# A two-layer graph network on one core: the split of the gathered rows in layer 1 gets six slots, a copy in PSUM, and a bias in three bfloat16 rows

## The chip, the core and the metric

One Trainium2 chip, one of its cores. The time is device microseconds (us) of one execution of the whole program. Inside the core five engines run their own instruction streams and meet at semaphores: PE (matrix), DVE (vector), ACT (scalar), POOL (GpSimd, here the issuer of the gathers) and SP (sync, here an issuer of plain transfers and a relay of semaphores). SBUF is the working memory with 128 partitions, PSUM is the memory that matmuls write.

## The reference, cut to what matters

There are 6250 nodes of 512 features and 100000 edges, sorted by their destination `dst`. Layer 0 is an attention layer. Layer 1 is a mean over the incoming edges of a node, two linear maps, a bias and a layer norm:

```python
h = jnp.maximum(_layernorm(x), 0.0)
x = x + _L0_gnn_ref(h, edge_attr_8, src, dst, ...)        # attention over edges, 8 heads
h = jnp.maximum(_layernorm(x), 0.0)
# layer 1
neigh_sum = segment_sum(h[src], dst, num_segments=n)
neigh_mean = neigh_sum / maximum(deg, 1.0)[:, None]
y = h @ W_self.T + neigh_mean @ W_neigh.T + bias
mu, var = mean(y), mean((y - mu) ** 2)
x = x + ((y - mu) * rsqrt(var + 1e-5)) * gamma + beta
```

The destinations are drawn as 6250 times the square of a uniform number, so the first nodes have many edges and the last ones few.

## The kernel before, in words

**Edges.** The sorted edges are cut into columns of 128, two columns make a *pair*, and there are 392 pairs. A *node tile* is 128 consecutive nodes, 49 in all (`NT`). A node tile uses the pairs from `lo` to `hi`; `bounds` reads both from a small table. The pair `lo` is shared with the tile before. Tile 0 walks over 56 pairs, tile 1 over 23, tile 2 over 18, and the last tiles over 3 to 5.

**Sum over edges.** In both layers POOL gathers the rows of a pair's 256 source nodes with two indirect transfers (`gathers`, L656) into a ring of 8 pairs, `g_ring` (`RING`, 1024 floats wide per pair). DVE writes a one-hot matrix per column (L1445: is the edge's destination node m of this tile?), and PE multiplies it with the gathered rows and accumulates in a PSUM bank of the tile (`ps[0]` or `ps[1]`). The one-hot of the pair `lo` is made early (`hot_first`, buffers `ohr_first`), those of the others by `hot_rest` into one buffer per column (`ohr_rest`), so a one-hot waits until PE has used the one before it.

**Layer 1 and its split.** PE multiplies in the format fp32r, which keeps fewer bits than float32. So every gathered pair is split: ACT writes a rounded part `hi_r` (`split`, L828, one instruction over 1024 columns), DVE subtracts it from the gathered pair and writes the rest `lo_r` (`new_pair1`, L1676, one instruction over 1024 columns), and PE adds both parts (`add1`, L1095, four matmuls a pair). Both have 3 slots (`WORK`). Two pairs are split ahead of the loops; then ACT and DVE each fill pair `u+1` in the step of pair `u`. ACT waits with `slot_free` until the tile's first pair and pair `u-2` are multiplied. After its split ACT also copies the source indices of pair `u+8` for POOL (`stage`, L728).

**What orders a pair.** A gather lands, SP counts it (L574) and raises `in1`; ACT splits and raises `hi1`; DVE subtracts and raises `lo1`; PE multiplies. POOL reuses a place of the ring when `lo1` says that the subtraction of eight pairs before is done.

**What orders a tile.** PE's `tile1(d)` runs: the first pair of tile d; `own1` of tile d-2 (bias L1128, eight-fold matmul L1130); the second pair; half of `neighbours1` of tile d-2 (L1139); the third pair; the other half; the transposes of tile d-1 (L1116, L1121); and the remaining pairs one after the other. The bias is a matmul of a row of ones with the bias row in float32. Meanwhile ACT and DVE do the layer norm of older tiles (`between1`).

**Weights of layer 1.** SP loads `ws`, `wn` and the rows of bias, gamma and beta after it has relayed all gathers of layer 0. They lie in `scan`, whose last reader of layer 0's preparation is PE's L1049.

Of the kernel before, what the change touches and what calls it, by code (L numbers as in the profile page):

```python
# [13 lines left out]
F32 = mybir.dt.float32  # L14
F32R = mybir.dt.float32r
# [30 lines left out]
RING = 8  # L46
WEIGHED, WORK = 5, 3
ACT_HEADS = 4
AHEAD = 2
GW = 2 * DIM  # L50
# [22 lines left out]
def gnn_kernel(nc, x, src, dst, dist, w0t, b0, att_src, att_dst, wst, wnt, bias, gamma, beta, out):  # L73
# [17 lines left out]
    with ctx:  # L91
# [19 lines left out]

        src_e = sb("src_e", [P, TILES + 2 * (RING + 1)], I32)
        src_g = sb("src_g", [P, TILES], I32)
# [55 lines left out]
        with nc.sbuf_tensor("msg", [P, WEIGHED * GW], F32) as msg:  # L169
            pass  # L170
        hi_r = sb("hi_r", [P, WORK * GW], F32R)
        lo_r = sb("lo_r", [P, WORK * GW], F32R)
# [4 lines left out]
        ps = [ctx.enter_context(nc.psum_tensor(f"bank{b}", [P, 512], F32)) for b in range(8)]  # L177


        below = hn[0][0:64, 0:PAIRS]  # L180
        src_c = ex_buf[0:ROWS, 0:ROW_EDGES].bitcast(I32)
        dst_c = ex_buf[0:ROWS, ROW_EDGES:2 * ROW_EDGES].bitcast(I32)
# [36 lines left out]
        row_bias, row_gamma, row_beta = (scan[:, (2 * KC + q) * DIM:(2 * KC + q + 1) * DIM] for q in range(3))  # L219
        ones_r = cont[:, :]  # L220
        ex3 = ex_buf[:, :].rearrange("p (t h) -> p t h", h=EW)
# [180 lines left out]

        def slot_free(eng, firsts, u, done_f, done_b):

            wait(eng, done_f, firsts)
            wait(eng, done_b, u)

        def load_row(eng, row, of, signal):
# [4 lines left out]
        def _(sp):  # L413
# [262 lines left out]
        def _(act):  # L676
# [227 lines left out]
        def _(pe):  # L904
# [278 lines left out]
        def _(dve):  # L1183
# [564 lines left out]
```

## Time and profile before

| what | value |
|---|---|
| median of 3 runs | 3315.97 us (3302.5 to 3319.96) |
| the profiled execution | 3318.13 us |
| span of its trace (first to last instruction) | 3316.3 us |
| granted TensorE clock, mean | 0.884 |
| busy share of the span | PE 82%, POOL 70%, DVE 65%, ACT 40% |
| matmul of layer 1's first pair starts | 1989.59 us |

The profiled execution lies 2 us above the median, and its trace starts and ends within 2 us of its own time. All spans below are microseconds from the start of the trace. PEclk is the TensorE clock as a share of full speed: 1.00 is 2.4 GHz, 0.50 is 1.2 GHz.

### The profile page before, as it was taken

Reading aid. Unit: us, or ns where it says so; the run is one execution under the profiler, and the core shown is the slowest. Engines: PE = TensorE matmul, PEld = TensorE weight load, DVE = VectorE, ACT = ScalarE, POOL = GpSimd, SP = SyncE. Lnnn points to the kernel's source line nnn. Section 1 sums busy time; section 2 is a strip of 40 time slices with the busy share of each in tenths; the row PEclk is TensorE's granted clock in tenths of the full one; section 3 lists DMA queues with packets and bytes.
Section 4 is the critical chain, followed back from the end, with each engine's and each line's share of the span. In section 5 each row is a group of like instructions: output and inputs, shape, how many; then the busy total and the mean of one; then the engine's idle time right before and its main releaser. Section 6 shows DMA issues by size and latency. Waiting matters only on the chain.

```text
span 3316.3 us, 69830 instructions
## 1 busy us (share of the span) xinstructions
PE 2734.7 (82%) x11615; PEld 1538.8 (46%) x11616; DVE 2160.7 (65%) x4390; ACT 1319.3 (40%) x3738; POOL 2308.8 (70%) x2074
## 2 busy tenths in 40 slices
PE   6887999871499999999999966677788888888997
PEld 2434776550255555555555433334444444444443
DVE  7786665454766666666666765556667777666665
ACT  2330000001345555555666653334444454444443
POOL 3556777775477777777777648887878877766561
PEclk9997998775699999999999985557788999989898
DMA  4553443320367777777777766566666677656552
GB/s 116 136 148 91 118 120 95 77 47 6 111 197 203 214 216 221 229 230 233 239 240 231 228 217 172 170 172 180 187 203 200 201 213 218 201 177 191 165 176 90
DMA packets 237136, 570.23 MB, mean 172 GB/s; under 512 B 69163, under 2 KB 69164, under 8 KB 236970
## 3 DMA queue, kind: packets, MB, share of 16 engines
q0 software_dynamic: 137984, 412.77, 44.4%
q10 hardware_dynamic: 65538, 132.16, 12.1%
q1 hardware_dynamic: 33576, 24.88, 2.7%
q8 instruction: 12, 0.20, 0.0%
q14 instruction: 26, 0.21, 0.0%
HBM read 515.71 MB, written 52.54 MB: 171 GB/s over the span
## 4 chain that ended last, share of the span: by engine, by line
PE 40%; issue 19%; POOL 13%; DVE 11%; DMA 9%; DVEq 3%; ACT 2%; ACTq 1%; POOLq 0%; SPq 0%
PE bank L1095 11%; PE bank L1059 11%; POOL es_r L637 9%; PE bank L1130 7%; DMA g_ring<-h_tab,idx_ring 6%; PE bank L1139 5%; POOL g_ring L656 4%; PE bank L1128 2%; PE bank L958 2%; DVE st L1204 1%; PE bank L1061 1%; DMA xt<-x 1%; DVE lo_r L1676 1%; DVE ohr_rest L1445 1%; DVE hn L1628 1%
## 5 line engine op out<-in xcount | busy, mean ns | idle before, releaser
L656 POOL DMA_INDIRECT g_ring<-h_tab,idx_ring x1568 | 1771.7, 1130 | 672.2 <-issue 406.1
L1059 PE MATMUL bank<-msg,oh_rest 128*128 x1560 | 855.2, 637 | 69.8 <-DVE oh_rest L1445 53.8
L828 ACT ACTIVATE hi_r<-g_ring (+1 forms) x392 | 414.3, 1058 | 624.7 <-PE bank L1095 325.9
L1676 DVE TENSOR_TENSOR lo_r<-g_ring,hi_r (+1 forms) x392 | 480.2, 1225 | 199.4 <-ACT hi_r L828 180.6
L1095 PE MATMUL bank<-hi_r,ohr_rest 128*128 x780 | 424.5, 544 | 188.2 <-DVE ohr_rest L1445 187.9
L751 ACT ACTIVATE msg<-g_ring,coef (+1 forms) x1572 | 418.2, 336 | 284.4 <-SPq L562 164.8
L637 POOL DMA_INDIRECT es_r<-es_tab,st_i x392 | 408.1, 1041 | 131.1 <-issue 128.1
L1061 PEld LDWEIGHTS bank<-ex_buf,oh_rest 128*128 128x128 f32 x1560 | 296.4, 190 | 373.2 <-issue 373.2
L1599 DVE TENSOR_TENSOR msg<-g_ring,coef (+1 forms) x393 | 377.6, 961 | 134.6 <-SPq L562 84.9
L1445 DVE TENSOR_SCALAR oh_rest<-iod,dst_e 128x128 f32<-128x128 f32 x780 | 237.9, 314 | 213.1 <-PE bank L1061 180.6
L1445 DVE TENSOR_SCALAR ohr_rest<-iod,dst_e 128x128 fp32r<-128x128 f32 x780 | 213.6, 296 | 238.5 <-PE bank L1095 216.3
L1095 PE MATMUL bank<-lo_r,ohr_rest 128*128 x780 | 352.1, 451 | 0.0
L1095 PEld LDWEIGHTS bank<-hi_r,ohr_rest 128*128 128x128 f32 x780 | 169.5, 217 | 367.0 <-issue 345.4
L1007 PE MATMUL bank<-es,g_ring 128*128 128x200 bf16 x2352 | 302.0, 271 | 0.0
L1059 PEld LDWEIGHTS bank<-msg,oh_rest 128*128 128x128 f32 x1560 | 235.1, 190 | 85.9 <-issue 85.1
L1130 PE MATMUL bank<-scan,hT 128*128 128x512 f32 x392 | 230.7, 743 | 0.0
L1061 PE MATMUL bank<-ex_buf,oh_rest 128*128 x1560 | 222.6, 215 | 0.0
L723 ACT COPY ex_buf<-edf 128x512 f32<-128x512 f32 (+1 forms) x13 | 8.2, 633 | 535.8 <-DVE edf L1518 535.8
L1007 PEld LDWEIGHTS bank<-es,g_ring 128*128 128x128 bf16 x2352 | 197.7, 104 | 47.5 <-issue 11.8
L728 ACT COPY idx_ring<-src_e (+1 forms) x800 | 145.6, 184 | 137.9 <-DVE scan L1533 49.1
L1095 PEld LDWEIGHTS bank<-lo_r,ohr_rest 128*128 128x128 f32 x780 | 174.6, 224 | 43.9 <-issue 22.5
L958 PE MATMUL bank<-g_ring,hT 128*128 128x512 f32 x392 | 183.7, 614 | 0.0
(187 smaller groups left out, 2820.1 us busy)
## 6 DMA issues: line engine op xcount, KB each, us to landing
ex_buf<-node_tab ACTq DMA_DIRECT2D x49, 512.0 KB
g_ring<-h_tab,idx_ring POOLq DMA_INDIRECT x1568, 3.8
xt<-x ACTq DMA_DIRECT2D x94, 256.0 KB, 3.7
h_tab<-ho SPq DMA_DIRECT2D x49, 256.0 KB, 2.9
ex_buf<-low_rows ACTq DMA_DIRECT2D x49, 256.0 KB
x_tab<-hn ACTq DMA_DIRECT2D x49, 256.0 KB, 4.2
h_tab<-ho ACTq DMA_DIRECT2D x49, 256.0 KB
ho<-h_tab ACTq DMA_DIRECT2D x49, 256.0 KB, 4.2
```

The lines of the kernel that those rows point to most:

```text
L637: pool.indirect_dma_start(es_r[k][:, c * HEADS:(c + 1) * HEADS], None, es_tab, bass.IndirectOffsetOnAxis(ap=st_i[k][:, c:c + 1], axis=0)). ...
L656: pool.indirect_dma_start(g_ring[:, k * GW + t * DIM:k * GW + (t + 1) * DIM], None, table, bass.IndirectOffsetOnAxis(ap=idx_ring[:, 2 * m ...
L751: last = act.activation(msg[:, bass.ds((u % WEIGHED) * GW + col, HEAD_DIM)], g_ring[:, bass.ds((u % RING) * GW + col, HEAD_DIM)], ACT.Copy ...
L828: act.activation(ring(hi_r, u, WORK, GW), ring(g_ring, u, RING, GW), ACT.Copy).then_inc(hi1, 1)
L1007: last = mm(o, ohv[k][q][:, edges], es3[:, (3 * q + m) * SPREAD:(3 * q + m + 1) * SPREAD], start=False, stop=(q == 1 and m == 2), skip_gro ...
L1059: mm(ps[k][:, :], one_hot[:, :], msg[:, bass.ds((u % WEIGHED) * GW + t * DIM, DIM)], start=start, stop=True, skip_group_check=True)
L1061: return mm(ps[2 + k][:, 0:EW], one_hot[:, :], ex_buf[:, bass.ds((2 * u + t) * EW, EW)], start=start, stop=True, skip_group_check=True)
L1095: last = mm(ps[k][:, :], one_hot[:, :], part[:, bass.ds((u % WORK) * GW + t * DIM, DIM)], start=start and part is hi_r, stop=True, skip_gr ...
L1130: last = mm(ps[6 + k][:, :], hT[k][:, c * P:(c + 1) * P], ws[:, c * DIM:(c + 1) * DIM], start=False, stop=False)
L1445: return ts(o, iod[k][:, :], dst_e[:, bass.ds(2 * u + t, 1)], None, ALU.is_equal)
L1599: tt(msg[:, bass.ds((u % WEIGHED) * GW, heads * HEAD_DIM)].rearrange("p (a e) -> p a e", e=HEAD_DIM), g_ring[:, bass.ds((u % RING) * GW, h ...
L1676: tt(ring(lo_r, u, WORK, GW), ring(g_ring, u, RING, GW), ring(hi_r, u, WORK, GW).bitcast(F32), ALU.subtract).then_inc(lo1, 1)
```

## The change

1. The split parts move from 3 slots of their own to 6 slots (`SPLIT`) that lie over `ex_buf` and `coef`, which only layer 0 reads. Three pairs are split ahead of the loops, then ACT and DVE fill pair `u+2` in the step of pair `u` (`EARLY`). ACT's wait `slot_free` becomes a wait for the pair five before the one that it fills.
2. ACT writes the rounded part of the pair's second column twice: into `hi_r`, and once more, 512 columns, into one of two places of a PSUM bank pair (`hi_p`). DVE subtracts in two instructions of 512 columns; the second reads the rounded part from PSUM.
3. The bias becomes three bfloat16 rows whose sum is the float32 row. They lie on partitions 0, 32 and 64 of a 96-row tile, and one bfloat16 matmul adds them. DVE builds them at the start of layer 1.
4. SP loads layer 1's weights and rows when PE has finished L1049, before it relays layer 0's gathers.

```diff
-            with sp.Fori(0, PAIRS // RING) as i:            # relay of layer 0's gathers
...
-            sp.sem_inc(in0, AHEAD - 1)
-
+            sp.wait_ge(t_bt, -(-TPC // 4))
             sp.dma_start(ws..., wst...).then_inc(s_w1, 16)
...
+            with sp.Fori(0, PAIRS // RING) as i:
+                for k in range(RING):
+                    sp.wait_ge(g_in[k], 32 * (i + 1))
+                    sp.sem_inc(in0, 1)
+            sp.sem_inc(in0, AHEAD - 1)
...
             def split(u):
                 act.wait_ge(in1, u + 1)
-                act.activation(ring(hi_r, u, WORK, GW), ring(g_ring, u, RING, GW), ACT.Copy).then_inc(hi1, 1)
+                act.activation(ring(hi_r, u, SPLIT, GW), ring(g_ring, u, RING, GW), ACT.Copy)
+                if from_tile(u, 2):
+                    act.wait_ge(lo1, u - 1)
+                act.activation(hi_p[:, bass.ds((u % 2) * DIM, DIM)].bitcast(F32R),
+                               g_ring[:, bass.ds((u % RING) * GW + DIM, DIM)], ACT.Copy).then_inc(hi1, 1)
                 stage(u + RING, idx1)

             def new_pair1(d, u):
-                slot_free(act, d + 1, u, done_f1, done_b1)
+                act.wait_ge(done_b1, u - SPLIT + 1 + WORK)
                 split(u)
...
-                mm(ps[6 + k][:, :], ones_r, row_bias[0:1, :], start=True, stop=False)
+                mm(ps[6 + k][:, :], ones_b, bias_b, start=True, stop=False)
...
             def new_pair1(u):
                 dve.wait_ge(hi1, u + 1)
-                tt(ring(lo_r, u, WORK, GW), ring(g_ring, u, RING, GW), ring(hi_r, u, WORK, GW).bitcast(F32),
-                   ALU.subtract).then_inc(lo1, 1)
+                slot, raw = (u % SPLIT) * GW, (u % RING) * GW
+                tt(lo_r[:, bass.ds(slot, DIM)], g_ring[:, bass.ds(raw, DIM)],
+                   hi_r[:, bass.ds(slot, DIM)].bitcast(F32), ALU.subtract)
+                tt(lo_r[:, bass.ds(slot + DIM, DIM)], g_ring[:, bass.ds(raw + DIM, DIM)],
+                   hi_p[:, bass.ds((u % 2) * DIM, DIM)], ALU.subtract).then_inc(lo1, 1)
...
-            dve.memset(ones_r, 1.0).then_inc(m_one, 1)
-            for u in range(2):
+            dve.wait_ge(s_w1, 80)
+            dve.memset(bias_b, 0.0).then_inc(m_one, 1)
+            dve.memset(ones_b, 0.0).then_inc(m_one, 1)
+            dve.wait_ge(m_one, 2)
+            for m in range(3):
+                copy(part_b, rest_f if m else row_bias[:, :]).then_inc(m_one, 1)
+                dve.wait_ge(m_one, 4 * m + 3)
+                tt(rest_f, rest_f if m else row_bias[:, :], part_b, ALU.subtract).then_inc(m_one, 1)
+                copy(bias_b[32 * m:32 * m + 1, :], part_b[32 * m:32 * m + 1, :]).then_inc(m_one, 1)
+                dve.memset(ones_b[32 * m:32 * m + 1, :], 1.0).then_inc(m_one, 1)
+                dve.wait_ge(m_one, 4 * m + 6)
+            for u in range(EARLY + 1):
                 new_pair1(u)
```

In the loops the calls `new_pair1(u + 1)` of ACT and DVE become `new_pair1(u + EARLY)`, with `EARLY` 2. SP raises `in1` once more at its end (`EARLY - 1`) for the last pair's look ahead.

## Rows read from the trace of the kernel before

**Rows 1.** Windows: us; busy (count) PE, PEld, DVE, ACT, POOL; PEclk; DMA share; GB/s

```profile
1989.59:2231.32 241.73, 163.03 (x332) 92.95 (x333) 129.60 (x243) 91.29 (x161) 193.87 (x158) 0.53 0.60 170
2231.32:2555.98 324.66, 256.66 (x700) 137.42 (x699) 210.08 (x402) 143.72 (x256) 259.48 (x214) 0.82 0.66 191
2555.98:2715.54 159.56, 135.60 (x418) 72.90 (x419) 117.61 (x227) 78.69 (x142) 127.78 (x105) 0.95 0.69 206
2715.54:3272.53 556.99, 500.31 (x1497) 264.49 (x1497) 376.57 (x748) 248.37 (x449) 358.63 (x301) 0.92 0.61 186
```

**Rows 2.** Waits of POOL, 2800 to 3316: us, times, longest

```profile
POOL g_ring L656 <- DVE lo_r L1676: 95.2, 31, 5.7
```

**Rows 3.** Timeline of tile 0: start, duration in us, engine, line, [idle before]

```profile
2100.64 1.23 DVE L1676 TENSOR_TENSOR lo_r<-g_ring,hi_r  x1 [1.53 <-ACT hi_r L828]
2101.10 1.59 POOL L656 DMA_INDIRECT g_ring<-h_tab,idx_ring  x1 [0.30 <-issue]
2101.79 0.48 DVE L1445 TENSOR_SCALAR ohr_rest<-iod,dst_e 128x128 fp32r<-128x128 f32 x2
...
2105.28 1.06 ACT L828 ACTIVATE hi_r<-g_ring  x1 [1.87 <-SPq L574]
...
2106.72 1.23 DVE L1676 TENSOR_TENSOR lo_r<-g_ring,hi_r  x1 [1.39 <-ACT hi_r L828]
```

**Rows 4.** Timeline of the end of layer 0's preparation

```profile
870.60 0.68 DVE L1585 TENSOR_TENSOR ex_buf<-ex_buf,bank 128x512 f32<-128x512 f32 x1
870.82 0.95 POOL L656 DMA_INDIRECT g_ring<-h_tab,idx_ring  x1 [0.30 <-issue]
...
878.53 0.33 PE L1049 MATMUL bank<-ident,scan 128*128 128x128 f32 x1 [0.54 <-DVE ex_buf L1585]
...
881.36 2.75 DVE L1599 TENSOR_TENSOR msg<-g_ring,coef 128x768 f32<-128x768 f32 x3
```

**Rows 5.** Groups by shape, 2800 to 3270 us: count | busy us, mean ns | idle before

```profile
L1676 DVE TENSOR_TENSOR lo_r<-g_ring,hi_r x122 | 149.4, 1225 | 8.9 <-issue 2.6
L828 ACT ACTIVATE hi_r<-g_ring x122 | 128.6, 1057 | 197.3 <-PE bank L1095 170.2 <-SPq L574 25.6
...
L1445 DVE TENSOR_SCALAR ohr_rest<-iod,dst_e 128x128 fp32r<-128x128 f32 x244 | 69.9, 300 | 137.6 <-PE bank L1095 126.5 <-issue 9.6
...
L1685 DVE TENSOR_TENSOR yo<-yo,scan 128x512 f32<-128x512 f32 x25 | 16.9, 674 | 0.0
...
L839 ACT COPY hT<-bank 128x512 f32<-128x512 f32 x26 | 15.1, 579 | 0.0
```

**Rows 6.** PE's timeline of tile 31, with five pairs after its first

```profile
2970.73 0.49 PE L1095 MATMUL bank<-hi_r,ohr_first 128*128 x1 [0.65 <-issue]
...
2971.86 1.12 PE L1128 MATMUL bank<-scan,cont 1*128 1x512 f32 x2
2972.91 3.70 PE L1130 MATMUL bank<-scan,hT 128*128 128x512 f32 x8
...
2984.00 0.50 PE L1095 MATMUL bank<-hi_r,ohr_rest 128*128 x1 [0.31 <-DVE ohr_rest L1445]
...
2985.94 0.49 PE L1095 MATMUL bank<-hi_r,ohr_rest 128*128 x1 [0.74 <-DVE ohr_rest L1445]
...
2988.25 0.49 PE L1095 MATMUL bank<-hi_r,ohr_first 128*128 x1 [1.12 <-issue]
```

**Rows 7.** PE's timeline, first matmuls of tiles 18 and 19

```profile
2715.54 0.49 PE L1095 MATMUL bank<-hi_r,ohr_first 128*128 x1 [1.12 <-DVE lo_r L1676]
...
2734.10 0.50 PE L1095 MATMUL bank<-hi_r,ohr_first 128*128 x1 [0.63 <-DVE lo_r L1676]
```

**Rows 8.** Timeline at the end of layer 0 and between the layers

```profile
1952.51 0.40 SPq L565 DMA_DIRECT2D scan<-wst  x1
...
1954.62 0.44 SPq L409 DMA_DIRECT2D scan<-beta  x1
...
1984.51 1.23 DVE L1676 TENSOR_TENSOR lo_r<-g_ring,hi_r 128x1024 fp32r<-128x1024 f32 x1 [9.60 <-ACT hi_r L828]
```

More of the change, by code:

```diff
@@ L46 @@
 RING = 8
-WEIGHED, WORK = 5, 3
+WEIGHED, WORK, SPLIT = 5, 3, 6
 ACT_HEADS = 4
-AHEAD = 2
+AHEAD, EARLY = 2, 2
 GW = 2 * DIM
@@ L110, in gnn_kernel @@
         row_ad = sb("row_ad", [P, DIM])
-        src_e = sb("src_e", [P, TILES + 2 * (RING + 1)], I32)
+        src_e = sb("src_e", [P, TILES + 2 * (RING + EARLY)], I32)
         src_g = sb("src_g", [P, TILES], I32)
@@ L170, in gnn_kernel @@
             pass
-        hi_r = sb("hi_r", [P, WORK * GW], F32R)
-        lo_r = sb("lo_r", [P, WORK * GW], F32R)
+        past_msg = sb("past_msg", [P, 2 * WORK * GW])
         mT = [sb(f"mT{k}", [P, DIM]) for k in range(2)]
@@ L175, in gnn_kernel @@
         g_ring = sb("g_ring", [P, RING * GW])
-        ps = [ctx.enter_context(nc.psum_tensor(f"bank{b}", [P, 512], F32)) for b in range(8)]
+        banks = [ctx.enter_context(nc.psum_tensor(f"banks{b}", [P, 1024], F32)) for b in range(4)]
+        ps = [banks[b // 2][:, b % 2 * 512:(b % 2 + 1) * 512] for b in range(8)]
+        hi_p = banks[1]
         below = hn[0][0:64, 0:PAIRS]
+        hi_r = ex_buf[:, 0:SPLIT * GW].bitcast(F32R)
+        lo_r = coef[:, 0:SPLIT * GW].bitcast(F32R)
         src_c = ex_buf[0:ROWS, 0:ROW_EDGES].bitcast(I32)
@@ L219, in gnn_kernel @@
         row_bias, row_gamma, row_beta = (scan[:, (2 * KC + q) * DIM:(2 * KC + q + 1) * DIM] for q in range(3))
-        ones_r = cont[:, :]
+        spare = 2 * KC * DIM + 3 * DIM
+        bias_b = scan[0:96, spare:spare + DIM // 2].bitcast(BF16)
+        ones_b = scan[0:96, spare + DIM // 2:spare + DIM // 2 + P // 2].bitcast(BF16)
         ex3 = ex_buf[:, :].rearrange("p (t h) -> p t h", h=EW)
@@ L401, in tile_done @@
             eng.wait_ge(done_b, lo + WORK)
-        def slot_free(eng, firsts, u, done_f, done_b):
-            wait(eng, done_f, firsts)
-            wait(eng, done_b, u)
         def load_row(eng, row, of, signal):
@@ L556, in _ @@
             move(TPC - 1, 0, TPC // 2)
-            with sp.Fori(0, PAIRS // RING) as i:
-                for k in range(RING):
-                    sp.wait_ge(g_in[k], 32 * (i + 1))
-                    sp.sem_inc(in0, 1)
-            sp.sem_inc(in0, AHEAD - 1)
+            sp.wait_ge(t_bt, -(-TPC // 4))
             sp.dma_start(ws.rearrange("p (k n) -> p k n", k=KC),
@@ L1085, in _ @@
             node_tiles(pe, tile0, 4)
-            pe.wait_ge(m_one, 1)
+            pe.wait_ge(m_one, 14)
             pe.sem_inc(done_a1, 1)
@@ L1094, in add1 @@
                 for part in (hi_r, lo_r):
-                    last = mm(ps[k][:, :], one_hot[:, :], part[:, bass.ds((u % WORK) * GW + t * DIM, DIM)],
+                    last = mm(ps[k][:, :], one_hot[:, :], part[:, bass.ds((u % SPLIT) * GW + t * DIM, DIM)],
                               start=start and part is hi_r, stop=True, skip_group_check=True)
@@ L1707, in body @@
                     hots(u)
-                    new_pair1(u + 1)
+                    new_pair1(u + EARLY)
                 def between():
@@ L1715, in between @@
                         hot_first(1, d + 1, hi, 1 - k, ohr_first, hot_f1, done_f1)
-                second_then_rest(dve, lo, hi, hots, between, body, after=lambda u: new_pair1(u + 1))
-            dve.memset(ones_r, 1.0).then_inc(m_one, 1)
-            for u in range(2):
+                second_then_rest(dve, lo, hi, hots, between, body, after=lambda u: new_pair1(u + EARLY))
+            part_b, rest_f = ex_buf[:, 6 * GW:6 * GW + DIM // 2].bitcast(BF16), ex_buf[:, 6 * GW + DIM // 2:6 * GW + DIM // 2 + DIM]
+            dve.wait_ge(s_w1, 80)
[9 more added lines that the diff above has]
+                dve.wait_ge(m_one, 4 * m + 6)
+            for u in range(EARLY + 1):
                 new_pair1(u)
```

3 lines of the change are left out of this document (2 added, 1 removed).

## The prediction

> **What bounds the kernel now.** The change touches layer 1, the last 1330 us, so I read the page only to see that no engine is full there, and then cut that stretch at the starts of node tiles 0, 2, 11 and 18 and read the windows [rows 1]. A pair is two gathers, so half of POOL's count is the pairs. Stretch A (tiles 0 and 1): 241.73 us for 79 pairs, 3.06 us a pair. B (tiles 2 to 10): 324.66 us for 107 pairs, 3.03. C (tiles 11 to 17): 159.56 us for 52.5 pairs, 3.04. D (tiles 18 to 47): 556.99 us for 150.5 pairs, 3.70. Three stretches with tiles of 56 down to 7 pairs keep one pace per pair, POOL is busy 80% of each, and in A the clock is at 0.53, so that PE can't be short of time there. Only in D does POOL wait for anybody: in the waits, DVE's subtraction holds it 95.2 us [rows 2]. So A, B and C go at POOL's issue, D at PE and the engines that feed it.
>
> Why is the pace 3.03? In the timeline of tile 0 [rows 3] a gather takes 1.59 us although others take 0.95 [rows 4], with 0.30 between two. Two of them at their shortest make 2 × (0.95 + 0.30) = 2.50 us a pair. The long one started at 2101.10, inside the subtraction that ran from 2100.64 to 2101.87, and ended at 2102.69, 0.82 us behind that subtraction. The reader is to see that the one-hots at 2101.79, which also overlap it, add nothing. I went through POOL's and DVE's timelines of layer 1 for this: 352 gathers start inside L1676 and end 0.82 us (median) behind it; of those that start outside any subtraction, none takes over 1.00 us. This accounts for the pace: a subtraction of 1.23 us, less the 0.13 by which 0.95 exceeds 0.82, leaves 1.10 us in which a start (one each 1.25 us) is caught and held for half of it on average: 1.10 / 1.25 × 0.55 = 0.48 us a pair, 2.98 in all. The layer norm's few two-input instructions hold some more.
>
> **Does a subtraction that reads PSUM also hold POOL?** In [rows 4] DVE's L1585, which reads one operand from PSUM, runs from 870.60 to 871.28; a gather starts inside it at 870.82 and takes 0.95. The next gathers to 878 us fall the same way, also 0.95. So it does not. And the one-hots, with one SBUF tensor, don't: at 2101.79 [rows 3] they ran beside a gather that lost nothing by them. Here the Trainium skill (SBUF — State Buffer, Who interferes with whom) speaks against the change's worth: `tensor_scalar` can enter two-port modes and then lock GpSimd out for its whole length. By that rule the gathers freed from the subtraction would fall on the pair's two one-hots instead, up to 0.6 us, and A and B would gain about 40 us where the row's reading gives 61. The row decides.
>
> **The change, part by part.**
>
> *The gathers' pace.* Only the first half of each subtraction still has two SBUF inputs. 512 columns of that kind take 0.67 us (L1685 [rows 5]). By the same sum 0.54 / 1.25 × 0.27 = 0.12 us a pair; with 0.02 for the layer norm the pace is 2.64. Bounds: 2.50 if the phases miss each other. They could: ACT starts 2.59 us behind a pair's last gather (2102.69 to 2105.28 [rows 3]), its two passes take 1.06 and about 0.58, DVE follows 0.38 later, so the first half runs from 4.6 to 5.3 us behind it, while starts lie at 4.05 and 5.30. Upper bound 2.85, if the half hits nearly always. A: 79 × (3.06 − 2.64) = **33 us**. In B PE has the tiles' fixed work too, at half clock for part of it (PEclk 0.82 [rows 1]), and PE at half clock can't hold 2.64 with 10 to 18 pairs a tile; I take 2.77: 107 × 0.26 = **28 us**.
>
> *ACT's second pass.* 512 columns lie near L839's 0.58 us [rows 5]; bounds 0.5 and 0.8. ACT then needs 1.06 + 0.58 and the small index copy with its addresses, an estimated 1.9 us a pair. Hidden behind POOL's 2.64 in A and B. In D it is hidden by ACT's waits for PE, 170 us in 470 [rows 5], of which 122 × 0.58 = 71 us are taken. Without that cover it would cost 0.58 us a pair, 87 us in D.
>
> *DVE's two halves.* 0.67 + 0.68 = 1.35 against 1.23: +0.13 us a pair, more if the added addresses (two more per pair) show. In A to C the waits for ACT hide it. In D, DVE is what spaces the last pairs of a tile: 2984.00 to 2985.94 is 1.94 us with waits for the one-hot [rows 6], while PE's own work is about 1 us. So 0.13 lands on the path for each pair after the third: 2 a tile, 0.3 us. Bounds 0 and 0.5 us a pair.
>
> *The bias.* From L1128 to L1130 is 1.05 us on PE's path in every tile [rows 6]. A bfloat16 matmul of 512 columns is not in the trace; four of fp32r take 1.13 us with the first one's start-up, so 0.28 bounds it above. Gain 0.77, I take 0.8 with the share at half clock: 0.8 a tile.
>
> *Six slots and two ahead.* They lift ACT's waits for PE, which nobody waited for in D: L1676 idles 8.9 us there, none of it for ACT [rows 5]. What sets PE's pace at a tile's end is the one-hot, and its single buffers stay. Nothing gained, 0 to 10 us as bound (PE's rare waits for `lo_r`, as 1.12 [rows 7]). At the start a third pair is split before the first matmul, some 3 us; POOL's ring of eight pairs covers it, cost 0 in A.
>
> *C.* Freed from POOL, these tiles fall on PE and DVE. A six-pair tile takes 18.56 us [rows 7], which becomes 18.56 − 0.8 + 0.3 = 18.1; each pair more is about 1.9 (the 1.94 above). Tiles of 7 pairs: 20.0, of 8: 21.9. Four and three of them: 145.7 against 159.56: **14 us**. *D:* 30 tiles × (0.8 − 0.3) = **15 us**.
>
> *The weights' move.* SP issues five transfers, 2.5 us [rows 8], now when L1049 ends, 878.9; behind them in SP's queue waits the relay `in0`, which ACT and DVE need from 881.4 [rows 4]. At most 1 us late; the eight gathers in the ring have landed, and the weights' transfers lie beside later ones. Price 2 us, without cover 10. At the old place nobody waited for the weights: nothing gained.
>
> *DVE's start of layer 1.* Fourteen small instructions; the six over 512 columns at most 0.69 each, the rest an estimated 0.2, with the waits between them 6 to 7 us. DVE idled 9.60 us there, until the first pair had landed and was rounded [rows 8]. Hidden; uncovered 7. ACT's longer split delays the first subtraction 0.6. Together with the queue: −3.
>
> Sum: 33 + 28 + 14 + 15 − 3 = 87. The profiled execution took 3318, so 3231; it lies 2 above the median of the runs, which gives **3230**.
>
> **Rivals.**
>
> *Half relief (0.17): about 3280.* PE at half clock, longer landings at a higher rate (DMA share already 0.66), or phases that lock the half onto a start leave 2.85 in A and B: 79 × 0.21 + 107 × 0.18 = 36, C 5, D nothing, −3: 38. For it: 0.53 and 0.82 of the clock. Against: a busier PE raises its clock. One-hots that hold a gather in the subtraction's place (0.04 of the 0.17) end here too: windows of 0.30 us twice a pair, held together as one of 0.5, add some 0.15 us a pair, 2.8 in A and B.
>
> *More than forecast (0.13): 3185.* The phases miss: 2.50 gives A 44, and 2.64 gives B 41; C 20; D 30, if DVE's 0.13 doesn't reach PE and the clock of 0.92 rises a little: 135 − 3 = 132.
>
> *No relief (0.05): 3303.* PSUM's operand doesn't free POOL when ACT writes the bank beside it; left are D's 15 and 3 in C, less 3.
>
> *The other side (0.04): slower, 3345.* DVE's pair gets longer than its work: more register work a pair for the added addresses and a wait for ACT's second pass in each. Pairs after the third in tiles 11 to 47 are about 90; the tiles save 37 × 0.8 = 30. With the gathers' 61 it takes 0.98 us more a pair to eat all; at 1.3 it is 117 − 88 = 29 us slower. Against it: DVE idles 126 us for PE in D [rows 5], and the subtractions follow ACT at once there.
>
> **How the numbers follow.** Forecast 0.61, its own range 3205 to 3262. The range of all goes from 3188, short of the rival with the fastest gathers, to 3285, behind half relief. About 0.5% (17 us) is what a measurement of this kernel tells from none. Faster: forecast, half relief, more, and a part of no relief: 0.91. Same 0.05, slower 0.04.
>
> **What would show it.** After the change POOL's gathers that start inside the second half last 0.95, and the windows over tiles 0 and 1 show 2.5 to 2.75 us a pair; L656's mean falls from 1.21 to about 1.0. ACT's pair is 1.6 us, DVE's 1.35. The bias group's mean is below 0.5. First waits of POOL for DVE come earlier than 2800 us, in tiles of about ten pairs. Wrong would make it: gathers that end 0.82 us behind the PSUM half; tiles of the late run above 17.5 us for five pairs; a layer 1 that starts late.

## The result: faster, and by more than the range allowed

| | median | runs | ratio to before |
|---|---|---|---|
| before | 3314.51 us | 3302.5 to 3319.96 (4) | |
| after | 3173.53 us | 3173.31 to 3179.28 (4) | 0.9614 [0.9579, 0.9649] |

The kernel became 141 us faster. The forecast was 87, and the range ended at 3188. The profiled execution took 3173.55 us (span 3171.7); its mean granted clock rose from 0.884 to 0.914.

The windows over the changed kernel, cut at the same node tiles as [rows 1] (us; busy (count) PE, PEld, DVE, ACT, POOL; PEclk; DMA share; GB/s):

```profile
1992.41:2194.71 202.30, 147.08 (x332) 85.25 (x333) 141.52 (x322) 130.89 (x237) 154.76 (x157) 0.64 0.71 203
2194.71:2477.91 283.20, 220.06 (x690) 125.13 (x690) 217.56 (x508) 200.22 (x364) 218.00 (x215) 0.92 0.74 220
2477.91:2627.66 149.75, 123.01 (x411) 70.15 (x412) 120.01 (x281) 106.48 (x192) 113.33 (x113) 0.98 0.77 233
2627.66:3130.89 503.23, 441.27 (x1466) 250.15 (x1467) 380.67 (x895) 327.81 (x597) 293.19 (x290) 0.97 0.64 200
```

Against [rows 1], A fell by 39.4 us (forecast 33), B by 41.5 (28), C by 9.8 (14) and D by 53.8 (15). Layer 1 starts 2.8 later (3), and from tile 48's start to the end it takes 2.9 less. Together that is the 144.6 between the two spans. The reader is to see the clock beside the lengths: 0.64, 0.92, 0.98, 0.97, against 0.53, 0.82, 0.95, 0.92.

**The gathers.** The timeline of tile 0 after the change, which answers [rows 3]:

```profile
2051.45 0.68 DVE L1685 TENSOR_TENSOR coef<-g_ring,banks  x1
2051.47 0.63 PE L1101 MATMUL banks<-coef,ohr_rest 128*128 x1
2051.51 0.95 POOL L658 DMA_INDIRECT g_ring<-h_tab,idx_ring  x1 [0.30 <-issue]
...
2052.05 0.53 DVE L1451 TENSOR_SCALAR ohr_rest<-iod,dst_e 128x128 fp32r<-128x128 f32 x2
...
2053.59 0.69 DVE L1683 TENSOR_TENSOR coef<-g_ring,ex_buf  x1 [1.02 <-ACT banks L833]
...
2054.02 1.09 POOL L658 DMA_INDIRECT g_ring<-h_tab,idx_ring  x1 [0.30 <-issue]
```

The gather of 2051.51 starts inside the half that reads PSUM and takes 0.95, the one-hots of 2052.05 beside it. The one of 2054.02 starts inside the half with two SBUF inputs, which ends at 2054.28, and ends at 2055.11, 0.83 behind it. From POOL's and DVE's timelines of A: before, 79 of 157 gathers, past the start of tile 0 nearly every second one, started inside L1676 and took 1.53 us on average, the other 78 took 0.948. After, 67 of 156 start inside L1683 and take 1.05, the other 89 again 0.95. Per pair that is 0.08 us held in place of 0.58.

**The late run.** PE's groups over all of D (count | busy us, mean ns | idle before), first of the kernel before:

```profile
L1130 PE MATMUL bank<-scan,hT 128*128 128x512 f32 x240 | 142.0, 746 | 0.0
...
L1128 PE MATMUL bank<-scan,cont 1*128 1x512 f32 x60 | 40.0, 751 | 0.0
```

and then of the changed one:

```profile
L1136 PE MATMUL banks<-scan,hT 128*128 128x512 f32 x240 | 114.8, 623 | 0.0
...
L1134 PE MATMUL banks<-scan 96*128 96x512 bf16 x30 | 13.8, 460 | 0.0
```

The bias shrank, as was meant. But the 240 matmuls of `own1` behind it, which the diff does not touch, shrank by 27 us as well. PE's timeline of a tile in the kernel before shows how they were long:

```profile
2810.29 0.40 PE L1095 MATMUL bank<-lo_r,ohr_first 128*128 x1
2810.62 1.12 PE L1128 MATMUL bank<-scan,cont 1*128 1x512 f32 x2
2811.68 5.40 PE L1130 MATMUL bank<-scan,hT 128*128 128x512 f32 x8
2816.51 0.80 PE L1095 MATMUL bank<-hi_r,ohr_rest 128*128 x1
```

Up to the bias everything runs at 2.4 GHz (0.40 for a 512-column matmul, 1.12 for the bias, as in [rows 6]). Behind it the eight matmuls take 4.83 us to the next one. Tile 31's eight start at 2972.91 [rows 6] and take 3.13 to the matmul that follows them:

```profile
2976.04 0.79 PE L1095 MATMUL bank<-hi_r,ohr_rest 128*128 x1
```

The window over the 4.83 us has PE busy all the time, and a granted clock of 0.65: for most of it the clock stood at 1.2 GHz.

```profile
2811.68:2816.51 4.83, 4.83 (x10) 2.05 (x9) 3.22 (x8) 2.11 (x4) 3.92 (x4) 0.65 0.66 219
```

The same place after the change, in tile 30:

```profile
2847.00 0.39 PE L1134 MATMUL banks<-scan 96*128 96x512 bf16 x1
2847.23 3.60 PE L1136 MATMUL banks<-scan,hT 128*128 128x512 f32 x8
2850.26 0.79 PE L1101 MATMUL banks<-ex_buf,ohr_rest 128*128 x1
```

The bias costs 0.23 us from start to start, the eight matmuls 3.03, and the granted clock over them is 1.00:

```profile
2847.23:2850.26 3.03, 3.03 (x9) 1.35 (x8) 2.62 (x7) 3.01 (x6) 2.65 (x2) 1.00 0.65 191
```

To see where D's 54 us went I cut each of its 30 tiles at four starts on PE: its first matmul, the bias, the first matmul of `own1`, and the one that follows `own1`. Sums over D in us, for the kernels of the experiments too:

| kernel | first pair | bias | own1 | rest of the tile | D |
|---|---|---|---|---|---|
| before | 37.5 | 38.0 | 125.1 | 356.5 | 557.0 |
| after | 35.4 | 8.6 | 97.8 | 361.4 | 503.2 |
| before_bias | 33.0 | 7.5 | 93.7 | 356.2 | 490.4 |
| before_psum | 37.4 | 38.7 | 124.4 | 362.9 | 563.4 |
| bias_one_row | 37.4 | 38.7 | 126.0 | 363.6 | 565.7 |
| bias_96_rows | 33.8 | 30.0 | 92.1 | 362.6 | 518.5 |
| one_row_bf16 | 36.7 | 10.3 | 104.6 | 362.4 | 514.1 |

Before to after: bias −29.4, own1 −27.3, first pair −2.1, rest +4.9.

**DVE and ACT**, in groups of 2700 to 3171 us, which answer [rows 5]:

```profile
L830 ACT ACTIVATE ex_buf<-g_ring x125 | 132.0, 1056 | 14.6 <-PE banks L1101 10.8 <-issue 2.1 <-SPq L575 0.3
...
L1683 DVE TENSOR_TENSOR coef<-g_ring,ex_buf x126 | 87.2, 692 | 14.2 <-issue 4.3
L1685 DVE TENSOR_TENSOR coef<-g_ring,banks x126 | 85.8, 681 | 0.0
L833 ACT ACTIVATE banks<-g_ring x125 | 73.4, 588 | 18.4 <-DVE coef L1685 18.3
```

ACT's second pass takes 0.588 us and DVE's pair of halves 1.373. ACT's idle time for PE fell from 170 to 11 us. The waits of the same stretch (us, times, longest) show that it waits for DVE's statistics of the layer norm instead, and that POOL waits about as long for DVE as in [rows 2]:

```profile
ACT sd L857 <- DVE mv L1213: 107.3, 28, 5.3
POOL g_ring L658 <- DVE coef L1685: 102.5, 38, 5.4
```

Layer 1's start, from the timeline, which answers [rows 8]:

```profile
1983.78 0.69 DVE L1683 TENSOR_TENSOR coef<-g_ring,ex_buf 128x512 fp32r<-128x512 f32 x1 [5.25 <-ACT banks L833]
```

DVE still idled 5.25 us here, so the work on the bias rows ahead of it was hidden.

### The profile page after: what moved, and what is told of

Read it like the earlier page. It is cut to its first block, busy times and chain, and to the rows that moved or that the text cites. A ratio compares the mean times of both kernels' runs of the same rounds, so it can differ in the third digit from the quotient of the medians.

```text
span 3171.7 us, 72484 instructions
## 1 busy us (share of the span) xinstructions
PE 2610.4 (82%) x11566; PEld 1502.6 (47%) x11567; DVE 2189.8 (69%) x4797; ACT 1527.9 (48%) x4133; POOL 2150.8 (68%) x2074
## 4 chain that ended last, share of the span: by engine, by line
PE 36%; issue 18%; POOL 13%; DMA 11%; DVE 11%; DVEq 4%; ACT 3%; ACTq 2%; SPq 0%; POOLq 0%
PE banks L1065 11%; POOL es_r L639 10%; PE banks L1101 9%; DMA g_ring<-h_tab,idx_ring 8%; PE banks L1136 5%; PE banks L1145 5%; POOL g_ring L658 4%; PE banks L964 2%; DVE st L1210 1%; DMA xt<-x 1%; PE banks L1067 1%; DVE coef L1685 1%; DMA es_r<-es_tab,st_i 1%; DVE ohr_rest L1451 1%; DVEq L320 1%
## 5 line engine op out<-in xcount | busy, mean ns | idle before, releaser
L658 POOL DMA_INDIRECT g_ring<-h_tab,idx_ring x1568 | 1614.0, 1029 | 692.6 <-issue 416.1
L1065 PE MATMUL banks<-msg,oh_rest 128*128 x1560 | 855.4, 637 | 69.8 <-DVE oh_rest L1451 55.3
L753 ACT ACTIVATE msg<-g_ring,coef (+1 forms) x1572 | 418.2, 336 | 284.8 <-SPq L569 169.7
L1101 PE MATMUL banks<-ex_buf,ohr_rest 128*128 x780 | 410.7, 526 | 165.6 <-DVE ohr_rest L1451 164.9
L830 ACT ACTIVATE ex_buf<-g_ring (+1 forms) x393 | 415.3, 1057 | 170.6 <-SPq L575 131.0
L1067 PEld LDWEIGHTS banks<-ex_buf,oh_rest 128*128 128x128 f32 x1560 | 296.5, 190 | 373.2 <-issue 373.2
L1683 DVE TENSOR_TENSOR coef<-g_ring,ex_buf (+1 forms) x393 | 272.4, 693 | 122.4 <-ACT banks L833 93.1
L1101 PE MATMUL banks<-coef,ohr_rest 128*128 x780 | 338.2, 434 | 0.0
L1013 PE MATMUL banks<-es,g_ring 128*128 128x200 bf16 x2352 | 302.8, 271 | 0.0
L1065 PEld LDWEIGHTS banks<-msg,oh_rest 128*128 128x128 f32 x1560 | 235.2, 190 | 86.0 <-issue 84.6
L1685 DVE TENSOR_TENSOR coef<-g_ring,banks (+1 forms) x393 | 267.6, 681 | 0.0
L833 ACT ACTIVATE banks<-g_ring (+1 forms) x393 | 230.6, 587 | 43.9 <-DVE coef L1685 43.1
L1101 PEld LDWEIGHTS banks<-coef,ohr_rest 128*128 128x128 f32 x780 | 167.8, 215 | 43.1 <-issue 21.9
```

The source lines that it names most:

```text
L658: pool.indirect_dma_start(g_ring[:, k * GW + t * DIM:k * GW + (t + 1) * DIM], None, table, bass.IndirectOffsetOnAxis(ap=idx_ring[:, 2 * m ...
L753: last = act.activation(msg[:, bass.ds((u % WEIGHED) * GW + col, HEAD_DIM)], g_ring[:, bass.ds((u % RING) * GW + col, HEAD_DIM)], ACT.Copy ...
L830: act.activation(ring(hi_r, u, SPLIT, GW), ring(g_ring, u, RING, GW), ACT.Copy)
L1013: last = mm(o, ohv[k][q][:, edges], es3[:, (3 * q + m) * SPREAD:(3 * q + m + 1) * SPREAD], start=False, stop=(q == 1 and m == 2), skip_gro ...
L1065: mm(ps[k][:, :], one_hot[:, :], msg[:, bass.ds((u % WEIGHED) * GW + t * DIM, DIM)], start=start, stop=True, skip_group_check=True)
L1067: return mm(ps[2 + k][:, 0:EW], one_hot[:, :], ex_buf[:, bass.ds((2 * u + t) * EW, EW)], start=start, stop=True, skip_group_check=True)
```

## The experiments

Theory: two separate gains, one from gathers no longer held (A and B), one from the bias matmul, which in float32 over a single row was long and left the following matmuls at the low clock. Each run is timed beside runs of the kernel before on the same chip. The kernel before had medians of 3304.7 us beside half_sbuf, no_psum, before_psum and bias_one_row, 3307.6 beside before_bias, bias_96_rows, three_slots and weights_late, 3310.1 beside the other four, and 3314.5 in the result above. So medians of different groups compare only to some 10 us, and their ratios compare better. The lengths of the four stretches (us, with PEclk), from the windows of each profiled run, cut at the same tiles:

| kernel | start | A | B | C | D | median | ratio to before |
|---|---|---|---|---|---|---|---|
| before | 1989.6 | 241.7 (.53) | 324.7 (.82) | 159.6 (.95) | 557.0 (.92) | | |
| after | 1992.4 | 202.3 (.64) | 283.2 (.92) | 149.8 (.98) | 503.2 (.97) | 3173.5 | 0.961 |
| half_sbuf | 1994.2 | 217.8 (.56) | 301.2 (.85) | 153.5 (.95) | 491.5 (.99) | 3197.8 | 0.967 [0.963, 0.971] |
| no_psum | 1987.4 | 241.3 (.52) | 325.2 (.79) | 155.5 (.94) | 493.6 (.99) | 3252.5 | 0.984 [0.979, 0.989] |
| before_psum | 1987.2 | 205.2 (.62) | 289.8 (.91) | 160.3 (.95) | 563.4 (.92) | 3245.5 | 0.980 [0.976, 0.985] |
| bias_one_row | 1991.6 | 204.9 (.58) | 295.8 (.90) | 164.3 (.94) | 565.7 (.92) | 3262.9 | 0.987 [0.983, 0.991] |
| before_bias | 1983.6 | 241.6 (.54) | 328.8 (.78) | 158.8 (.91) | 490.4 (.99) | 3250.6 | 0.984 [0.980, 0.987] |
| bias_96_rows | 1990.9 | 204.6 (.64) | 286.3 (.93) | 156.1 (.97) | 518.5 (.98) | 3199.0 | 0.967 [0.964, 0.971] |
| one_row_bf16 | 1992.2 | 206.0 (.62) | 284.8 (.91) | 157.6 (.95) | 514.1 (.97) | 3192.1 | 0.964 [0.960, 0.967] |
| three_slots | 1988.0 | 204.6 (.64) | 284.7 (.90) | 146.6 (.99) | 505.2 (.97) | 3166.4 | 0.958 [0.954, 0.961] |
| weights_late | 1992.0 | 203.0 (.62) | 281.5 (.93) | 150.1 (.98) | 503.7 (.97) | 3171.4 | 0.959 [0.955, 0.963] |
| after_again | 1995.3 | 203.6 (.64) | 286.5 (.90) | 152.5 (.97) | 495.7 (.99) | 3172.9 | 0.958 [0.956, 0.961] |
| single_late | 1989.3 | 205.7 (.62) | 283.5 (.92) | 150.1 (.98) | 493.2 (.98) | 3159.5 | 0.954 [0.952, 0.956] |
| late_three | 1988.9 | 204.8 (.63) | 283.8 (.90) | 146.7 (.99) | 492.0 (.99) | 3158.9 | 0.954 [0.952, 0.957] |

### The gathers: half_sbuf, no_psum, before_psum

Two halves as in the change, the copy in PSUM still written, but the second half reads SBUF:

```diff
-                   hi_p[:, bass.ds((u % 2) * DIM, DIM)], ALU.subtract).then_inc(lo1, 1)
+                   hi_r[:, bass.ds(slot + DIM, DIM)].bitcast(F32), ALU.subtract).then_inc(lo1, 1)
```

> The kernel after, but DVE's second half reads its rounded part from SBUF as the first one does; ACT still writes the PSUM copy, so both engines have the same instructions. Theory 1 (two SBUF inputs hold the gathers): gathers that start inside either half end 0.82 us behind it, the pace of tiles 0 and 1 goes from 2.56 back to 2.75 to 3.05 us a pair (stretch A 217 to 241 us against 202), B 297 to 325 against 283, the whole 3205 to 3265. Rival (the six slots and two ahead made the pace): A stays at 202, the whole within 10 us of 3173.

Measured: 3197.8, below the expected 3205 to 3265 and some 24 us above the changed kernel (18 by the ratios), with A at 2.76 us a pair where one subtraction gave 3.06 and the PSUM operand 2.56. The timeline of tile 0:

```profile
2103.68 0.68 DVE L1685 TENSOR_TENSOR coef<-g_ring,ex_buf  x1
2103.82 1.36 POOL L658 DMA_INDIRECT g_ring<-h_tab,idx_ring  x1 [0.30 <-issue]
```

The gather ends at 2105.18, 0.82 us behind the half in which it started. 79 of A's 157 gathers start inside a half and take 1.22 on average, against 1.53 inside the long subtraction. So cutting the subtraction in two is worth more in A (24 us) than the PSUM operand on top of it (16): 70 of the 79 start after the first half has ended, and are held to the end of the second alone. It is not always so. Over all of layer 1, 165 gathers start inside the first half, and 47 of them end 0.82 us behind the second one: they were held through both. With the PSUM operand none is (0 of 227). The prediction did not consider the cut by itself; it put all of the gain on the operand.

Without the copy and the cut, all else as changed:

```diff
-                if from_tile(u, 2):
-                    act.wait_ge(lo1, u - 1)
-                act.activation(hi_p[:, bass.ds((u % 2) * DIM, DIM)].bitcast(F32R),
-                               g_ring[:, bass.ds((u % RING) * GW + DIM, DIM)], ACT.Copy).then_inc(hi1, 1)
...
+                tt(lo_r[:, bass.ds(slot, GW)], g_ring[:, bass.ds(raw, GW)],
+                   hi_r[:, bass.ds(slot, GW)].bitcast(F32), ALU.subtract).then_inc(lo1, 1)
```

> The kernel after without the PSUM copy: ACT one pass, DVE one subtraction of 1024 columns, all else as after. Theory 1: A 241, B 318 to 325, C 155 to 160; D keeps its gain of 54 us if the slots or the bias made it: 3255 to 3270. Rival (slots made the gathers' pace): A 202, the whole 3170 or less, as ACT and DVE have less to do.

A and B return to 241.3 and 325.2, within 1 us of [rows 1], at clocks of 0.52 and 0.79. D stays short. The whole, 3252.5, ends just below the expected range.

The reverse, the kernel before with the copy and the cut alone:

```diff
-                act.activation(ring(hi_r, u, WORK, GW), ring(g_ring, u, RING, GW), ACT.Copy).then_inc(hi1, 1)
+                act.activation(ring(hi_r, u, WORK, GW), ring(g_ring, u, RING, GW), ACT.Copy)
+                if from_tile(u, 2):
+                    act.wait_ge(lo1, u - 1)
+                act.activation(hi_p[:, bass.ds((u % 2) * DIM, DIM)].bitcast(F32R),
+                               g_ring[:, bass.ds((u % RING) * GW + DIM, DIM)], ACT.Copy).then_inc(hi1, 1)
```

with DVE's two halves as in the change.

> The kernel before with the PSUM copy alone: three slots, one ahead, old bias, old place of the weights. Theory 1: A 202 to 210, B 283 to 297, C 150; D as before, 557, or up to 10 us longer by DVE's 0.13 us a pair: 3225 to 3240. Rival (the copy needs the six slots, as ACT with three waits for PE): the pace stays above 2.8, the whole 3270 or more.

A and B fall by 36.5 and 34.9, D rises by 6; the whole, 3245.5, lies 5 above the expected range. Both runs together show that the copy with its cut is all of A and most of B, and nothing of D.

### The bias: bias_one_row, before_bias, bias_96_rows, one_row_bf16

The changed kernel with the old bias matmul (and without DVE's work on the three rows):

```diff
-                mm(ps[6 + k][:, :], ones_b, bias_b, start=True, stop=False)
+                mm(ps[6 + k][:, :], cont[:, :], row_bias[0:1, :], start=True, stop=False)
```

> The kernel after with the bias as before: one float32 row against a row of ones. Theory 2 (the bias matmul is what made stretch D 54 us shorter, 25 by its own length and 27 by a clock of 0.97 instead of 0.92): D 545 to 557 us against 503, clock 0.92 to 0.93, the whole 3215 to 3230. Rival (the slots and the pairs split ahead keep the clock up): D 503 + 30 x 0.82 = 528, clock 0.97, the whole 3205.

It costs 89 us against the changed kernel: D +62.5, C +14.5, B +12.6. In D the matmul itself accounts for 30, and `own1` for 28. That is more than either theory gave (D 545 to 557, the whole up to 3230). D comes out 9 above the kernel before, 7 of them in the rest of the tiles, where DVE's two halves lie; and B and C, 27 us together, were in neither expectation.

The kernel before with the three bfloat16 rows alone (and DVE's work on them):

```diff
-                mm(ps[6 + k][:, :], ones_r, row_bias[0:1, :], start=True, stop=False)
+                mm(ps[6 + k][:, :], ones_b, bias_b, start=True, stop=False)
```

> The kernel before with the new bias alone. By the runs so far D should be 490 to 500 us at clock 0.97 to 0.99, A, B and C as before with at most 8 us less: the whole 3240 to 3255. Rival (the bias only helps when the slots let ACT run ahead): D above 530, the whole 3275 or more.

D falls to 490.4 at a clock of 0.99, 67 us less than before, while A, B and C stay. Its window:

```profile
2712.69:3203.09 490.40, 434.05 (x1466) 246.56 (x1467) 372.29 (x748) 249.57 (x450) 366.34 (x301) 0.99 0.70 211
```

Is it the length of the old matmul that costs so much, or that it runs over one row? The next kernel keeps float32 and its length, and takes 96 rows with 95 rows of zeros in the ones:

```diff
-                mm(ps[6 + k][:, :], ones_b, bias_b, start=True, stop=False)
+                mm(ps[6 + k][:, :], ones_f, row_bias[0:96, :], start=True, stop=False)
```

> The kernel after with a float32 bias matmul over 96 rows (one row of ones, the bias row on every partition): as long on PE as the old one over one row (two passes, 0.86 us at full clock), but with as many rows as the new one. Theory 2a (its length, and the work it puts between waits, costs the clock): as with the bias of one row, stretch D 560 to 570 us at clock 0.92, the whole 3255 to 3265. Rival 2b (that matmul over a single row is what the clock fell on): D 503 + 30 x 0.65 = 520 to 530 at clock 0.97 to 0.99, the whole 3195 to 3210.

Measured: 3199.0. Window of D and PE's timeline of one tile:

```profile
2637.87:3156.38 518.51, 455.38 (x1496) 258.83 (x1497) 386.17 (x896) 330.18 (x597) 294.69 (x290) 0.98 0.64 194
```

```profile
3011.20 1.02 PE L1133 MATMUL banks<-scan 96*128 96x512 f32 x2
3012.06 3.60 PE L1135 MATMUL banks<-scan,hT 128*128 128x512 f32 x8
3015.09 0.80 PE L1100 MATMUL banks<-ex_buf,ohr_rest 128*128 x1
```

The window of D with one row in float32 (bias_one_row) to set beside it:

```profile
2656.62:3222.32 565.70, 501.52 (x1496) 264.78 (x1497) 388.77 (x895) 330.38 (x597) 286.64 (x290) 0.92 0.59 178
```

The two kernels issue the same instructions on PE. With 96 rows the clock of D is 0.98 in place of 0.92, `own1` sums to 92.1 in place of 126.0, the bias to 30.0 in place of 38.7, and D is 47 us shorter. Some 12 of these are there at the high clock too: from start to start the bias over one row takes 1.05 and over 96 rows 0.86, the first pair ahead of it 1.12 and 1.03, `own1` behind it 3.14 and 3.03; that is 0.39 a tile. The other 35 are the clock. Its mean says the same: by PEclk, D ran at 1.2 GHz for about 2 × 0.08 × 566 = 91 us with one row and 2 × 0.02 × 519 = 21 with 96, and half of the difference is 35. What the length alone costs is 0.63 us a tile at the high clock (0.86 against 0.23), 19 us in D, and some 25 in all. The runs show that the clock follows the number of rows here; why it does so they don't show.

Last, a single bfloat16 row (the bias is then rounded to bfloat16, its two lower parts are left out):

```diff
-                mm(ps[6 + k][:, :], ones_b, bias_b, start=True, stop=False)
+                mm(ps[6 + k][:, :], ones_b[0:1, :], bias_b[0:1, :], start=True, stop=False)
```

> The changed kernel with the bias matmul over a single bfloat16 row, on partition 0, in place of 96 rows, so the two lower parts of the bias (below one part in 256 of it) are left out. It tells whether the low clock of stretch D goes with a matmul over one row of whatever format, or with the long one in float32. Single row of any format: the clock of D falls to about 0.94, tiles fall to half clock in the own matmuls behind it, D 530 to 560 us, total 3200 to 3230. Single row in float32 only (its 1.0 us in which the array works on one row): D stays within 5 us of 503 at 0.97, total 3168 to 3179. In either case L1134 itself takes about as long as over 96 rows, 0.4 us.

Measured: 3192.1 (3178.7 to 3202.0), 19 us above after_again in the same batch: between what the two theories gave, and D at 514 too. The matmul itself is 0.38 us long, no longer than over 96 rows, but with the gaps around it the tile's first pair, bias and `own1` take 1.12 + 0.31 + 3.14 in place of 1.03 + 0.23 + 3.03, which is 8 us in D without any change of clock. In two of D's 30 tiles the clock also falls behind it, one of them here, with a granted clock of 0.65 over the eight matmuls:

```profile
2994.79 0.38 PE L1134 MATMUL banks<-scan 1*128 1x512 bf16 x1
2995.10 5.40 PE L1136 MATMUL banks<-scan,hT 128*128 128x512 f32 x8
2999.93 0.79 PE L1101 MATMUL banks<-ex_buf,ohr_rest 128*128 x1
```

Counted over PE's timelines of D (30 tiles a kernel), tiles in which the clock was still high at the end of the first pair and fell in the bias or in `own1` (more than 3.6 us for `own1`):

| bias matmul | kernels | tiles |
|---|---|---|
| one row, float32, 1.05 us | before 11, bias_one_row 8, before_psum 9 | 28 of 90 |
| one row, bfloat16, 0.3 us | one_row_bf16 2 | 2 of 30 |
| 96 rows, float32, 0.9 us | bias_96_rows 0 | 0 of 30 |
| 96 rows, bfloat16, 0.23 us | after, after_again, half_sbuf, no_psum, before_bias, three_slots, single_late, late_three: 0; weights_late 1 | 1 of 270 |

Not counted are tiles in which the clock was already low in the first pair, ahead of any bias: 5 before, 8 after, 3 in after_again. In all 16 of them PE had idled 0.6 to 1.5 us just before that pair. The 2 of 30 tiles of the single bfloat16 row are too few to tell whether it lowers the clock a little or not at all.

### The slots and the place of the weights: three_slots, weights_late

```diff
-WEIGHED, WORK, SPLIT = 5, 3, 6
-AHEAD, EARLY = 2, 2
+WEIGHED, WORK, SPLIT = 5, 3, 3
+AHEAD, EARLY = 2, 1
...
-                act.wait_ge(done_b1, u - SPLIT + 1 + WORK)
+                act.wait_ge(done_f1, d + 1)
+                act.wait_ge(done_b1, u)
```

> The kernel after with three slots, one pair ahead and ACT's old waits. Theory: the six slots and the second pair ahead bring nothing, the whole 3170 to 3185, with A and B as after. Rival (ACT's two passes need the room): B 10 to 15 us longer, D 5 to 15 longer, the whole 3190 to 3205.

Measured: 3166.4, 4 below the expected range and not slower than the changed kernel; its stretches lie within 3.2 us of it. Layer 1 starts 4.4 earlier, but its start lies 2.9 apart in two executions of the same kernel (after, after_again), so that isn't put down to the two pairs split first. The six slots and the second pair ahead bring nothing.

For the weights, SP's five loads stand behind its relay of layer 0 again:

```diff
+            with sp.Fori(0, PAIRS // RING) as i:
+                for k in range(RING):
+                    sp.wait_ge(g_in[k], 32 * (i + 1))
+                    sp.sem_inc(in0, 1)
+            sp.sem_inc(in0, AHEAD - 1)
             sp.wait_ge(t_bt, -(-TPC // 4))
...
-            with sp.Fori(0, PAIRS // RING) as i:
-                for k in range(RING):
-                    sp.wait_ge(g_in[k], 32 * (i + 1))
-                    sp.sem_inc(in0, 1)
-            sp.sem_inc(in0, AHEAD - 1)
```

> The kernel after with the weights loaded at the end of layer 0 as before. Forecast: within 5 us of after, since nobody waited for the weights at either place; the first matmul of layer 1 within 2 us of 1992. Rival (the early load delays layer 0's relay or its gathers): layer 1 starts 3 or more earlier.

Measured: 3171.4, stretches within 1.7 us. The move brings and costs nothing that can be told.

### A better version: after_again, single_late, late_three

Kernels with one subtraction took 490 to 494 us for D, the changed one 503 (but half_sbuf, with two halves, 491.5 as well). So PSUM's copy was kept only where POOL sets the pace:

```diff
+AHEAD, EARLY, SINGLE = 2, 2, 18
...
+            for first, past, psum in ((3, SINGLE // 2, True), (SINGLE // 2, NT // 2 - 1, False)):
+                with eng.Fori(first, past) as j:
+                    body(2 * j, 0, psum)
+                    body(2 * j + 1, 1, psum)
...
+                if psum:
+                    tt(lo_r[:, bass.ds(slot, DIM)], g_ring[:, bass.ds(raw, DIM)],
+                       hi_r[:, bass.ds(slot, DIM)].bitcast(F32), ALU.subtract)
+                    tt(lo_r[:, bass.ds(slot + DIM, DIM)], g_ring[:, bass.ds(raw + DIM, DIM)],
+                       hi_p[:, bass.ds((u % 2) * DIM, DIM)], ALU.subtract).then_inc(lo1, 1)
+                else:
+                    tt(lo_r[:, bass.ds(slot, GW)], g_ring[:, bass.ds(raw, GW)],
+                       hi_r[:, bass.ds(slot, GW)].bitcast(F32), ALU.subtract).then_inc(lo1, 1)
```

with ACT's second pass under the same condition. late_three has three_slots' edit besides.

> The changed kernel once more, unaltered, so that the other runs of this batch stand against it on the same chip. Every theory expects 3173 within 8 us, ratio 0.957 to 0.965.

> The changed kernel, but the copy in PSUM and the two half subtractions only in node tiles 0 to 17; from tile 18 on ACT makes one pass a pair and DVE one subtraction of 1024 columns, so nothing of the result changes. Theory: in the late tiles POOL is not the bound, and the second half costs DVE time there. The variants with one subtraction took 490 to 494 us for tiles 18 to 47 (stretch D) against 503, so D falls by 10 to 12 us, A, B and C stay within 2 us, total 3160 to 3166. Rival a: part of D's early tiles still gains from the copy, then D falls by less than 5 and the total is 3169 to 3177. Rival b: the longer subtraction holds gathers again in D, and D rises by 5 or more, total above 3178.

> As single_late, and the split parts with three slots filled one ahead (over the same memory of layer 0). The run with three slots alone started layer 1 about 4 us earlier and was otherwise equal. If both add up: 3156 to 3162. Rival: in D a single subtraction needs the second pair of look ahead, because gathers held by it make the landings uneven; then D is 3 to 8 us longer than in single_late and the total is 3163 or more.

after_again repeated the result: 3172.9. single_late took 3159.5 (3155.0 to 3164.5), 13 below it with no overlap of the runs, so the version is better. The profiles locate only a part of that: D is 493.2 against 495.7 here and 503.2 in the first profile, since the number of tiles at low clock differs between executions of one kernel (3 and 8 of 30). The expectation of 10 to 12 us in D was for the most part that difference. Apart from the clock, the rest of the tile sums to 356.4 in single_late against 362.2 in after_again: 6 us that go with DVE's halves. 6 more of the profiled difference are the start of layer 1, in code that both kernels share, and no cause is shown for them. late_three took 3158.9 (3151.0 to 3163.6), the same within its spread. Relative to the original kernel both are at 0.954.

## Why the prediction was wrong, point by point

**What bounded A: right, its sum short.** POOL's issue set the pace, and the PSUM operand freed it. Forecast 2.64 us a pair and 33 us, measured 2.56 and 39.4. The sum took starts to fall by chance: 0.88 of them a pair inside the subtraction, each held 0.55. Measured was one a pair (79 for 79 pairs), held 0.58, so 0.58 us a pair in place of 0.48: with nearly every second gather caught, the starts don't fall by chance. After, it was 0.85 and 0.10, so 0.08 in place of 0.12. The Trainium skill (SBUF — State Buffer, Who interferes with whom) says that `tensor_scalar` can enter two-port modes that lock GpSimd out. That does not show in A: the 28 gathers that start inside a one-hot took 0.95 us, as the others did. One reading was too wide: of the 423 gathers that start outside L1676 before, 56 do take over 1.00 us, up to 1.44, and 55 of these start inside the layer norm's two-input instructions, none of them in A. And one thing was not weighed: most of A's relief comes with the cut into two instructions, before PSUM has any part in it (half_sbuf).

**The bias: the step that failed.** It was priced by its length on PE's path, 0.8 us a tile, and the clock of the work behind it was put at no change. At the high clock the length was right: 1.05 less 0.23 is 0.82, 25 us in D where the sum has 24. The matmul gave 29.4, since before the change it ran at the low clock in part of the tiles (1.27 us on average, not 1.05 in every one). What was missing is the state that it leaves: in 11 of 30 tiles the clock fell in or behind it, and `own1` gave another 27.3, of which 3.3 are 30 × (3.14 − 3.03) and 24 the half clock. In B the bias and `own1` gave 12.3 and 15.4. The rows were at hand: D's PEclk of 0.92 [rows 1] with PE busy 90% of it, and L1130's mean of 746 ns over D, with tile 31's eight in 3.70 us [rows 6]. The prediction took 0.92 as given and granted "the clock rises a little" only to a rival.

**D: 54 in place of 15.** Bias 29, `own1` 27 and the first pair 2, less 5 for the rest of the tile, where 9 (30 × 0.3) was put for DVE's two halves. At the high clock tile 32 went from 17.05 us to 16.16 (starts 2880.37 and 2896.53): 1.02 less for the first pair, bias and `own1` (0.8 was put), 0.13 more for the rest (0.3 was put).

**B: 41.5 in place of 28.** Here the two parts need each other. The bias alone gives B nothing (+4), since POOL's pace takes back what PE saves (rest of the tile 250 before, 280 in before_bias); the copy alone gives 35; both give 41.5. Over the whole kernel the parts alone gave 57 and 59 us, together 141. The forecast added its terms stretch by stretch, and used "PE at half clock can't hold 2.64" as a fixed fact of B.

**C: 9.8 in place of 14.** The bias and `own1` gave 10.4 there, the rest of the tiles rose by 2. The forecast's lengths, 20.0 and 21.9 us a tile, were nearly right: the five tiles that ran at the high clock throughout took 20.2 to 20.6 and 22.0 to 22.1, 1.4 more in all. The other 2.7 of the 4 us are tiles 11 and 16, at granted clocks of 0.95 and 0.92.

**Slots, weights, DVE's start: right.** Nothing gained by the slots or the weights' move, the prelude hidden (5.25 us of idle time left), layer 1 2.8 us later.

**ACT's pass and POOL's waits: right.** 0.588 against 0.58; the pass was hidden in D as far as the path goes, and POOL's first waits for DVE come before 2628 us (2, of 2.7 us). L658's mean in A and B is about 1.0.

**The rivals.** "More than forecast" named the right direction and one of the right causes (a clock above 0.92 in D), at D 30 and a chance of 0.13. Half relief and no relief are excluded by A, slower by the time.

## What to carry to other kernels

Where a matmul over one row stands in front of wide ones and the granted clock of that stretch is below 1, look at the durations of its successors, not at its own alone: the same float32 matmul over 96 rows with zeros gave 47 us back here. Price an edit on PE by what it does to the clock of the work behind it. Before moving an operand to PSUM to free the gathers, cut the instruction in two, since that alone gave more than half in the stretch that POOL bounds, and keep either only where the gathers are the bound. Where the two halves follow each other at once and both read two SBUF inputs, some gathers are still held through both (47 of 165 here).

## What the runs showed of the hardware

- A bfloat16 matmul of 512 columns lasts as long over one row as over 96 (0.38 and 0.39 us), but from start to start it and the work beside it lose 0.28 us a tile by the one row. In float32 it is 0.39, and D's granted clock was 0.92 with one row and 0.98 with 96. The Trainium skill (TensorE: Matmul & The Clock Gate, Single matmul latency) gives (398 + N) / 2.4 ns for a bfloat16 matmul over 128 rows at the full clock, by which 512 columns are an estimated 379 ns. The trace lies 3% above it, at 391 ns over 96 rows, with matmul ends that the profile models.
- A gather that starts inside a subtraction with two SBUF inputs ends 0.82 us behind that subtraction, whatever its length: the median over 79 gathers in 1.23 us ones and 67 in 0.69 us ones, in A. When a second such subtraction follows at once, part of the gathers (47 of 165 in half_sbuf) end 0.82 us behind that one instead. A gather that starts inside a subtraction with one PSUM input, or inside a one-hot, takes 0.95.
- DVE's subtraction does not get longer by the gathers that it holds: before, it takes 1.225 us on average with a gather starting inside it (351 times) and 1.226 with none near it (36 times).
